# Two-operand VectorE instructions in SCALAR_TENSOR_TENSOR form, and new queue orders, banks and dummy products, in an eight-core decoder kernel

## The chip, the cores and the metric

One program runs on all 8 cores of one Trainium2 chip, without talk between the cores. The metric is the device time of the slowest core in microseconds. Each core has TensorE (PE in the profile, its weight loads PEld), VectorE (DVE), ScalarE (ACT), GpSimd (POOL) and SyncE (SP, here only the queue of the DMAs). Each engine works its own list of instructions off in order, and semaphores tie the lists together.

## What is computed

Two decoder layers over x (4 x 256 x 256) and a context (4 x 256 x 64), all in float32. After each of six blocks x is replaced by layernorm(x + block(x)):

```
x = LN(x + mamba(x))          # gate, conv of 4 taps, 16 states: h = exp(dt*A)*h + dt*B*hs, y = sum C*h
x = LN(x + gram_attn(x, ctx)) # scores x @ gram, LN over columns with gamma and beta, softmax
x = LN(x + moe0(x))           # shared MLP 352 wide, 8 experts x 176, softmax scores, the best 2 kept
x = LN(x + hgrn(x))           # i = silu(Wi x)*sigmoid(-Wf x), a = sigmoid(Wf x), h = a*h + i, rms, gate
x = LN(x + graph(ctx, x))     # sim = Q K^T, the top 76 of each row kept, sigmoid, symmetrised, mixed with x
x = LN(x + moe1(x))           # 8 experts x 128, best 2 by softmax, shared MLP 256 wide
```

The router of moe0, which the change touches, is: scores = softmax(x Wr), the largest two kept, the others zero.

## The kernel before, in words

Each pair of cores shares one of the four sequences. A core owns 128 rows and also computes the 128 rows before them, since the state recurrences run along the sequence. So there are two units of work, HIST (u = 0) and OWN (u = 1). HIST goes as far as the first hgrn scan; OWN goes to the end.

The work is cut into steps (stage, unit, k), in eight chains named by one letter each: p (projection, convolution and step size of HIST), q (the same of OWN), g (gate), a (the graph block's mask: `adj` steps; 10 rounds of MAX8 and MATCH_REPLACE8 on each of two row tiles, L1168 and L1171), s (the scans: for each of 16 states of a unit ScalarE makes dA = exp(dt*A) with four ACTIVATEs at L951, GpSimd makes dt*B*hs at L571, VectorE scans 512 columns at L1218, and TensorE transposes the result at L605 in the step after), e (the sums over states: with ScalarE and TensorE at L962 and L795, with VectorE at L1233, or, in OWN, with GpSimd at L584 and TensorE at L790), 0 (layer 0 of HIST behind the scan) and 1 (the same of OWN, then hgrn and layer 1).

ORDER holds one string of letters for each of the four engines. Each letter stands for the next step of its chain, and an engine's instructions are written in exactly that order; a letter whose step has nothing for that engine does nothing there. BANK gives the PSUM bank of each product in TensorE's order. WARM gives how many dummy products with a zero tile (L616 and L781) TensorE makes ahead of a named product; in the scan stage they lie ahead of a transpose.

Which instructions the change touches: `rnmx` at L1045, the router's `sc` (L1050), `top2` (L1053) and `wf` (L1055), `dsc` (L1065, L1066), `wfb` (L1076), `du` (L1149), `sg` (L1249), `er` (L1274), `es2` (L1277) and `q` (L1311). rnmx, sc, top2, wf, er, es2, du and sg come once for each unit, the others once. `link` makes VectorE wait until the instruction just written has ended, since the next one reads it. All tiles named here lie in SBUF.

GpSimd's queue in the scan of OWN is, for each state, one L571 of 128 x 512, one small addition of the carried state (L576), for five states one L584 of 128 x 512, and the square roots (L524, a power) that the layer norms of HIST need in between.

## Time and profile before

| | |
|---|---|
| three runs | 164.4, 164.4, 163.88 us; median 164.4 |
| the profiled execution | 162.81 us, of it a span of 161.0 us on the slowest core (160.3 to 161.0 on the eight) |
| granted TensorE clock, mean of a core | 0.993 to 0.996 |
| busy: PE, DVE, ACT, POOL | 143.6, 119.2, 90.7, 60.1 us |
| costliest groups | ACT dA L951 38.8 us, DVE scan L1218 37.9 us, POOL L571 36.9 us |
| DMA | 16.16 MB, 35.4% of 16 engines' span |

Busy time is that of one execution on one core. A group of instructions has its count, its busy time and the mean of one. "Idle before" is the time in which the engine did nothing just ahead of the group, with what ended it. Instructions of VectorE overlap a little: the next starts before the one before has ended, so from start to start it is some 0.08 us less than the duration of one.

### The profile page before, as it was taken

The page shows a single profiled execution, that of the slowest core. Times are in us where ns is not written, and L with a number is a line of the kernel's source. Part 1 is how long each engine was busy: PE and PEld are TensorE (multiplying, and loading weights), DVE is VectorE, ACT ScalarE, POOL GpSimd, SP SyncE. Part 2 cuts the span into 40 slices and gives each one's busy share as a digit, 9 for nine tenths or more (in the row PEclk, how much of TensorE's full clock was granted, in tenths as well). Part 3 has the DMA queues.
Part 4 walks back from the last instruction along what each step waited for, and adds up shares of the span by engine and source line. Part 5 has one row for each costly group of instructions (what it writes and reads, how often), then busy time and mean ns, then how long its engine had stood idle before and what let it go on. Part 6 is the DMA issues. An engine that isn't in the chain of part 4 may idle for free.

```text
span 161.0 us, 2519 instructions; the slowest of 8 cores (160.3 to 161.0 us)
## 1 busy us (share of the span) xinstructions
PE 143.6 (89%) x786; PEld 108.2 (67%) x786; DVE 119.2 (74%) x280; ACT 90.7 (56%) x231; POOL 60.1 (37%) x103
## 2 busy tenths in 40 slices
PE   7998999989998799769969989999999986799980
PEld 7995977765746665625557667875678886654860
DVE  0059169899999999999999968978995585742312
ACT  3055589999999989977986524435331231031400
POOL 1004026996989699879851011100011101200001
PEclk9999999999999999999999999999999999999998
DMA  4791188595999990000000799500000000000000
GB/s 103 178 282 32 25 100 293 37 234 96 286 330 298 314 350 26 0 2 0 0 2 0 188 271 313 211 0 0 0 6 0 0 0 4 0 0 0 0 0 33
DMA packets 9102, 16.16 MB, mean 100 GB/s; under 512 B 1025, under 2 KB 5889, under 8 KB 8706
## 3 DMA queue, kind: packets, MB, share of 16 engines
q1 hardware_dynamic: 9090, 16.02, 35.4%
q8 instruction: 6, 0.10, 0.3%
q14 instruction: 6, 0.05, 0.1%
HBM read 15.85 MB, written 0.16 MB: 99 GB/s over the span
## 4 chain that ended last, share of the span: by engine, by line
PE 51%; DVE 19%; issue 15%; ACT 12%; POOL 1%; POOLq 0%; DVEq 0%; ACTq 0%
PE work L634 8%; DVE scan_space L1218 8%; ACT dA L951 6%; PE dA L634 6%; PE h_bank L634 6%; PE h_bank L616 4%; PE h_bank L675 4%; PE work L675 4%; PE h_bank L605 3%; PE y_bank L795 2%; PE y_bank L634 2%; ACT hc L962 2%; PE y_bank L790 2%; DVE bst L1011 2%; PE work L605 1%
## 5 line engine op out<-in xcount | busy, mean ns | idle before, releaser
L951 ACT ACTIVATE dA<-dts,a_neg 128x127 f32<-128x127 f32 x128 | 38.8, 356 | 2.0 <-DVE scan_space L1218 2.0
L571 POOL TENSOR_TENSOR scan_space<-du,scan_space 128x512 f32<-128x512 f32 x29 | 36.9, 1271 | 7.0 <-DVE du L1149 6.9
L1218 DVE TENSOR_TENSOR_SCAN scan_space<-dA,scan_space 128x512 f32<-128x512 f32 x32 | 37.9, 1213 | 1.2 <-ACT dA L951 1.0
L524 POOL TENSOR_TENSOR roots<-variances,mhalf 128x1 f32<-128x1 f32 x11 | 6.1, 553 | 60.3 <-DVE variances L1024 51.5
L605 PE MATMUL h_bank<-ident,scan_space 128*128 128x128 f32 x108 | 16.2, 275 | 3.7 <-DVE scan_space L1218 2.9
L605 PEld LDWEIGHTS h_bank<-ident,scan_space 128*128 128x128 f32 x108 | 12.4, 141 | 9.9 <-issue 7.3
L795 PE MATMUL y_bank<-hc,ident 128*128 128x512 f32 x30 | 15.4, 600 | 1.0 <-ACT hc L962 0.9
L1122 DVE SCALAR_TENSOR_TENSOR cv<-h_bank,channel,cv 128x128 f32<-128x128 f32 (+3 forms) x12 | 3.3, 342 | 9.6 <-ACT cv L894 9.6
L962 ACT ACTIVATE hc<-h_bank,c_cols 128x512 f32<-128x512 f32 x15 | 10.0, 675 | 0.2 <-PE h_bank L605 0.2
L616 PE MATMUL h_bank<-warmth 128*128 128x128 f32 x52 | 8.8, 343 | 1.0 <-POOL warmth L526 1.0
L616 PEld LDWEIGHTS h_bank<-warmth 128*128 128x128 f32 x52 | 8.5, 256 | 1.0 <-POOL warmth L526 1.0
L1233 DVE SCALAR_TENSOR_TENSOR acc<-h_bank,c_cols,acc 128x512 f32<-128x512 f32 x10 | 7.4, 736 | 0.4 <-PE h_bank L605 0.3
L1168 DVE MAX8 m<-wk 128x8 f32<-128x256 f32 x18 | 7.5, 418 | 0.0
L634 PE MATMUL work<-wg,xsT 128*128 128x352 f32 (+1 forms) x20 | 6.9, 466 | 0.6 <-ACT xsT L845 0.6
L584 POOL TENSOR_TENSOR scan_space<-scan_space,c_rows 128x512 f32<-128x512 f32 x5 | 6.3, 1269 | 1.7 <-DVE scan_space L1218 1.7
L1171 DVE MATCH_REPLACE8 wk<-m,wk 128x256 f32<-128x256 f32 x16 | 6.5, 409 | 0.0
L675 PE MATMUL h_bank<-wd,h_t 128*128 128x256 f32 x28 | 6.5, 379 | 0.0
L675 PE MATMUL work<-wd,h_t 128*128 128x256 f32 x28 | 6.4, 379 | 0.0
L795 PEld LDWEIGHTS y_bank<-hc,ident 128*128 128x128 f32 x30 | 4.7, 190 | 2.2 <-ACT hc L962 1.5
L870 ACT ACTIVATE h_tok<-work,roots 128x352 f32<-128x352 f32 (+2 forms) x7 | 3.8, 561 | 3.9 <-PE work L634 3.8
L790 PEld LDWEIGHTS y_bank<-half_ident,scan_space 128*128 128x128 f32 x40 | 5.1, 192 | 1.2 <-POOL scan_space L584 0.5
L634 PE MATMUL work<-wu,xsT 128*128 128x352 f32 x16 | 5.5, 464 | 0.3 <-DVE sg L1244 0.3
(281 smaller groups left out, 298.4 us busy)
## 6 DMA issues: line engine op xcount, KB each, us to landing
wu<-in_wu SPq DMA_DIRECT2D x5, 352.0 KB, 11.2
scan_space<-b_dram SPq DMA_DIRECT2D x6, 256.0 KB, 6.3
wd<-in_wd SPq DMA_DIRECT2D x4, 384.0 KB, 11.7
wg<-in_wg SPq DMA_DIRECT2D x4, 352.0 KB, 10.6
scan_space<-in_wg SPq DMA_DIRECT2D x1, 1280.0 KB, 9.1
scan_space<-in_wu SPq DMA_DIRECT2D x1, 1280.0 KB, 12.6
scan_space<-in_wd SPq DMA_DIRECT2D x1, 1280.0 KB, 15.2
w_in<-in_w_in SPq DMA_DIRECT2D x2, 256.0 KB, 3.4
```

Source lines behind the costliest of these rows:

```text
L571: gp.tensor_tensor(tile, du[:, u], b_rows[:, u, k:k + 1, :].to_broadcast([P, ET, P]), ALU.mult).then_inc(s["dbu_ready"], 1)
L605: return nc.tensor.transpose(dst, src, ident[:, :])
L616: mm(work[i][:, 0:P], warmth[:, :], warmth[:, :], start=True, stop=True)
L634: last = mm(t[:, col:col + width], lhs(c), rhs(c), start=(c == 0), stop=(c == depth - 1))
L675: last = mm(t[:, 0:H], h_t[lay][u][:, i, :], w[:, j, :], start=(i == 0), stop=(i == f.k_tiles - 1))
L790: last = mm(y_bank[:, e * P:(e + 1) * P], st[:, (u * N + k) % ST_RING, e, :], half_ident[:, :], start=False, stop=(k == last_y[u] and e == ...
L795: last = mm(y_bank[:, :], ident[:, :], hc[:, (hc_at[u, k] - 1) % HC_RING, :], start=False, stop=(k == last_y[u]))
L951: last = A(dA[i % DA_RING][:, t, 1:P], dts[:, u, t, 1:P], ACT.Exp, scale=a_neg[:, t, k:k + 1])
L962: A(hc[:, (at - 1) % HC_RING, :], h_bank[(turned_at[u, n] - 1) % H_BANKS][:, :], ACT.Copy, scale=c_cols[:, u, n:n + 1]).then_inc(s["hc_don ...
L1168: kept[lt] = mark(V.max(out=m8[:, lt, :], in_=src[:, lt, :]))
L1218: V.tensor_tensor_scan(st[:, i % ST_RING].rearrange("p t l -> p (t l)"), dA[i % DA_RING].rearrange("p t l -> p (t l)"), dbu[:, i % DBU_RIN ...
L1233: V.scalar_tensor_tensor(out=acc[:, u], in0=h, scalar=cn, in1=acc[:, u], op0=ALU.mult, op1=ALU.add).then_inc(s["acc_done"], 1)
```

## The change

The new helper `both(dst, a, b, op)` writes (a * 1.0) op b as one SCALAR_TENSOR_TENSOR, where a TENSOR_TENSOR a op b stood. It is used for rnmx, wf, dsc, wfb, du, sg, er, es2 and q. `top2` is no longer a copy of two columns but the maximum of them with themselves, through the same helper. `sc` was a TENSOR_SCALAR with two scalars of one column each; the second is now a tensor of 8 columns with step zero. The order of all four engines, the banks and the table of dummy products are new. The counts of instructions other than dummy products are the same.

```diff
@@ ORDER: all four strings new (pe, dve, act, pool)
-BANK = [int(c) for c in "6754126165752021021221022021037256514064376721403504731075305676340561734526313175"]
+BANK = [int(c) for c in "5134650526170621210200210120142756527103607143216231250251027170361602421562016717"]
 WARM = {
-    ('adjT', 0): 1,
+    ('G0_1', 0): 1,
+    ('T0_1', 0): 1,
     ('bb', 0): 2,
-    ('cT', 0): 2,
-    ('gate', 0): 2,
+    ('cT', 1): 4,
     ('hid0', 0): 18,
     ('hid1', 0): 4,
+    ('kv', 0): 1,
     ('logit1', 1): 3,
-    ('scan', 0, 1): 1,
-    ('scan', 0, 10): 3,
-    ('scan', 0, 16): 4,
-    ('scan', 0, 2): 2,
-    ('scan', 0, 4): 3,
-    ('scan', 0, 7): 1,
-    ('scan', 0, 9): 1,
-    ('scan', 1, 6): 3,
-    ('sim', 0): 3,
-    ('ss', 1): 6,
-    ('x5T', 1): 12,
-    ('yT', 0): 2,
+    ('mamba', 0): 3,
+    ('mamba', 1): 1,
+    ('scan', 0, 11): 2,
+    ('scan', 0, 12): 1,
+    ('scan', 0, 16): 2,
+    ('scan', 0, 3): 2,
+    ('scan', 0, 5): 4,
+    ('scan', 0, 8): 5,
+    ('scan', 1, 1): 2,
+    ('scan', 1, 6): 1,
+    ('sim', 0): 1,
+    ('ss', 1): 8,
+    ('x5T', 1): 13,
+    ('z', 1): 5,
 }
+            def both(dst, a, b, op):
+
+                return V.scalar_tensor_tensor(out=dst, in0=a, scalar=1.0, in1=b, op0=ALU.mult, op1=op)
...
-                    V.tensor_tensor(rnmx[u][:, :], rmx[u][:, :], rs, ALU.mult).then_inc(su["nmx_ready"][u], 1)
+                    both(rnmx[u][:, :], rmx[u][:, :], rs, ALU.mult).then_inc(su["nmx_ready"][u], 1)
...
-                    link(V.tensor_scalar(sc[u][:, :], exr[u][:, :], rri[u][:, 0:1],
-                                         root_at(roots, "xat0", 3, u) if SILU[u] else quad[u][:, 0:1], ALU.mult, ALU.mult))
+                    once = (root_at(roots, "xat0", 3, u) if SILU[u] else quad[u][:, 0:1]).to_broadcast([P, F0.experts])
+                    link(V.scalar_tensor_tensor(out=sc[u][:, :], in0=exr[u][:, :], scalar=rri[u][:, 0:1], in1=once, op0=ALU.mult,
+                                                op1=ALU.mult))
                     link(V.max(out=t8[u][:, :], in_=sc[u][:, :]))
-                    link(V.tensor_copy(top2[u][:, 0:2], t8[u][:, 0:2]))
+                    link(both(top2[u][:, 0:2], t8[u][:, 0:2], t8[u][:, 0:2], ALU.max))
                     link(V.match_replace(out=rest[u][:, :], in_to_replace=top2[u][:, :], in_values=sc[u][:, :], imm_value=0.0))
-                    link(V.tensor_tensor(wf[u][:, :], sc[u][:, :], rest[u][:, :], ALU.subtract))
+                    link(both(wf[u][:, :], sc[u][:, :], rest[u][:, :], ALU.subtract))
...
-                    V.tensor_tensor(du[:, u], dts[:, u], hs[:, :, lo:hi], ALU.mult).then_inc(s["du_ready"], 1)
+                    both(du[:, u], dts[:, u], hs[:, :, lo:hi], ALU.mult).then_inc(s["du_ready"], 1)
...
-                    V.tensor_tensor(sg[:, u], acc[:, u], sg[:, u], ALU.mult).then_inc(su["yg_ready"][u], 1)
+                    both(sg[:, u], acc[:, u], sg[:, u], ALU.mult).then_inc(su["yg_ready"][u], 1)
...
-                    link(V.tensor_tensor(er[u][:, :], es[u][:, :], root_at(roots, "out", 4, u), ALU.mult))
+                    link(both(er[u][:, :], es[u][:, :], root_at(roots, "out", 4, u), ALU.mult))
...
-                    e2 = mark(V.tensor_tensor(es2[u][:, :], es[u][:, :], es[u][:, :], ALU.mult))
+                    e2 = mark(both(es2[u][:, :], es[u][:, :], es[u][:, :], ALU.mult))
```

dsc, wfb and q are changed in the same way. Written out as steps, the new orders move these around the stages that the prediction speaks of:

- VectorE: before the last scan of OWN stood two rounds of the mask (one before the eighth scan of HIST, one before rnmx of HIST); now one stands there, between the thirteenth and the fourteenth scan of OWN. Three rounds now stand in a row between the products U1 and U2 of HIST's moe0. dts and du of OWN come before the fifth scan of HIST instead of before the tenth. The first scan of OWN stands before sg of HIST instead of behind it. The twelfth scan of OWN stands before rnmx, and the elementwise product U0 behind the fourteenth scan.
- ScalarE: the evacuation `gram`, and the tanh of `sim`, stand in the scan of OWN instead of before it; the fourteenth dA of OWN stands before the first Silu of moe0 instead of behind it.
- TensorE: the products of OWN for z and the transposed C stand before the first transposes of the scan instead of behind the fourth, and its dt, B and C products directly behind HIST's z. From HIST's product G0_2 to the end the order is nearly the same; the product `mamba` of OWN now stands before G0_3 instead of behind it.
- GpSimd: the same instructions before the last L571, with the one L584 of the eleventh state of OWN behind the fourteenth L571 instead of before the thirteenth.

## Rows read from the trace of the kernel before

**Rows 1.** The page: busy tenths in 40 slices of 4.0 us
```profile
PE   7998999989998799769969989999999986799980
...
DVE  0059169899999999999999968978995585742312
```

**Rows 2.** Windows: stretch, length, each engine's busy time, clock, DMA share, GB/s
```profile
22.50:53.80 31.30, 29.18 (x176) 21.02 (x175) 30.07 (x37) 30.67 (x92) 25.96 (x40) 1.00 0.85 220
53.80:81.80 28.00, 22.72 (x110) 14.70 (x111) 27.05 (x47) 24.40 (x69) 23.93 (x34) 1.00 0.24 85
81.80:89.50 7.70, 7.69 (x44) 5.78 (x44) 7.33 (x10) 5.66 (x13) 1.60 (x3) 1.00 0.01 1
89.50:126.00 36.50, 35.98 (x163) 27.09 (x163) 29.43 (x105) 12.94 (x25) 3.11 (x6) 1.00 0.35 109
```

**Rows 3.** Timeline, VectorE, 69 to 86 us: start, duration, engine, line
```profile
69.45 0.88 DVE L1277 TENSOR_TENSOR es<-es 128x1 f32<-128x1 f32 x1
...
74.79 1.08 DVE L1045 TENSOR_TENSOR rnmx<-rmx,roots 128x1 f32<-128x1 f32 x1
...
77.69 1.15 DVE L1050 TENSOR_SCALAR sc<-exr,rri,roots 128x8 f32<-128x8 f32 x1
...
79.09 0.17 DVE L1053 COPY top<-t 128x2 f32<-128x2 f32 x1
...
79.56 0.85 DVE L1055 TENSOR_TENSOR wf<-sc,rest 128x8 f32<-128x8 f32 x1
...
85.23 1.22 DVE L1218 TENSOR_TENSOR_SCAN scan_space<-dA,scan_space 128x512 f32<-128x512 f32 x1 [0.19 <-ACT dA L951]
```

**Rows 4.** Timeline, GpSimd, 69 to 82 us
```profile
69.04 1.27 POOL L571 TENSOR_TENSOR scan_space<-du,scan_space 128x512 f32<-128x512 f32 x1
...
74.58 1.27 POOL L584 TENSOR_TENSOR scan_space<-scan_space,c_rows 128x512 f32<-128x512 f32 x1
...
77.56 1.27 POOL L571 TENSOR_TENSOR scan_space<-du,scan_space 128x512 f32<-128x512 f32 x1
...
79.11 1.27 POOL L571 TENSOR_TENSOR scan_space<-du,scan_space 128x512 f32<-128x512 f32 x1
...
80.67 1.26 POOL L571 TENSOR_TENSOR scan_space<-du,scan_space 128x512 f32<-128x512 f32 x1
```

**Rows 5.** Timeline, VectorE, 102 to 110 us, the same lines in OWN
```profile
102.61 0.15 DVE L1277 TENSOR_TENSOR es<-es 128x1 f32<-128x1 f32 x1
...
107.63 0.16 DVE L1045 TENSOR_TENSOR rnmx<-rmx,roots 128x1 f32<-128x1 f32 x1
...
108.75 0.29 DVE L1050 TENSOR_SCALAR sc<-exr,rri,roots 128x8 f32<-128x8 f32 x1
...
109.75 0.17 DVE L1055 TENSOR_TENSOR wf<-sc,rest 128x8 f32<-128x8 f32 x1
```

**Rows 6.** Single lines: count, duration in ns as least/median/most, first and last start
```profile
L576 POOL TENSOR_TENSOR scan_space<-scan_space,carry x16: 198/199/653, 48.0 to 82.1; 128x4 f32<-128x4 f32 x16
L1249 DVE TENSOR_TENSOR sg<-acc,sg x2: 692/692/692, 53.1 to 88.7; 128x512 f32<-128x512 f32 x2
L1021 DVE SCALAR_TENSOR_TENSOR variances<-es,mv x2: 159/159/159, 71.0 to 103.5; 128x1 f32<-128x1 f32 x2
L1187 DVE SCALAR_TENSOR_TENSOR wk<-th,wk x1: 681/681/681, 122.5 to 122.5; 128x512 f32<-128x512 f32 x1
```

**Rows 7.** Timeline, VectorE, 34 to 36 us: a round, and what follows it
```profile
34.87 0.42 DVE L1168 MAX8 m<-sim 128x8 f32<-128x256 f32 x1
...
35.72 0.74 DVE L1233 SCALAR_TENSOR_TENSOR acc<-h_bank,c_cols,acc 128x512 f32<-128x512 f32 x1
```

**Rows 8.** Timeline, ScalarE, 51 us
```profile
51.00 0.59 ACT L845 ACTIVATE gram<-work 128x512 f32<-128x512 f32 x1
...
51.57 0.63 ACT L933 ACTIVATE th<-sim 128x512 f32<-128x512 f32 x1
```

**Rows 9.** Timeline, TensorE, 136 us: 12 dummy products, two records each
```profile
136.50 2.84 PE L616 MATMUL y_bank<-warmth 128*128 128x128 f32 x24
```

30 lines of the change are left out of this document (15 added, 15 removed).

## The prediction, made before the changed kernel was run

> **What bounds the kernel now.** I read the busy slices first, then the windows, then the chain of waits, and last the timelines. The slices [rows 1] show two shapes: VectorE at 9 from about 36 to 92 us, and TensorE at 9 almost everywhere, although part of its early busy time is dummy products. The windows [rows 2] separate them. From 22.5 to 53.8 us ScalarE (30.67 of 31.3) and VectorE (30.07) are both full. From 53.8 to 81.8 VectorE is full (27.05 of 28.0), while TensorE has 5.3 us of air, GpSimd 4.1 and ScalarE 3.6. From 81.8 to 126 TensorE is full (7.69 of 7.7, then 35.98 of 36.5) and VectorE has 7.1 us of air in the last 36.5. Behind 126 there is one dependent chain through hgrn and moe1. So VectorE's time before 81.8 us sets the start of a TensorE stretch whose length is fixed by its products, and what is saved on VectorE before 81.8 comes through to the end.
>
> **Instructions that take six times their time.** Four instructions of VectorE on one or eight columns, all in HIST's part, are long [rows 3], and the same lines in OWN's part are short [rows 5]: es2 0.88 against 0.15, rnmx 1.08 against 0.16, sc 1.15 against 0.29, wf 0.85 against 0.17. The GpSimd timeline of the same time [rows 4] says why. es2 ends at 69.45 + 0.88 = 70.33, the GpSimd product that began before it at 69.04 + 1.27 = 70.31. rnmx: 75.87 and 75.85. sc: 78.84 and 78.83. wf: 80.41 and 80.38. In OWN's part GpSimd has no such products. Each of the four sat out the GpSimd product that was running when it began. It works the other way too: the small addition of GpSimd takes 199 ns in the middle and 653 once [rows 6], and that one began at 53.24, inside the 692 ns of sg that began at 53.15.
>
> **What the new form saves.** If a SCALAR_TENSOR_TENSOR doesn't sit out GpSimd, the saving is 0.73 + 0.92 + 0.86 + 0.68 = 3.19 us [rows 3, 5]. sc on eight columns also gets cheaper: 0.29 with two column scalars, 0.17 for wf on eight columns [rows 5], so 0.12 us. Both lie in the stretch where VectorE is full. The other instructions of the change have no GpSimd work beside them, or (du, sg) make GpSimd wait rather than wait themselves. Their own time stays: a 512-column SCALAR_TENSOR_TENSOR with both operands in SBUF took 681 ns, the TENSOR_TENSOR sg 692 [rows 6]. On one column it took 159 ns against 150 to 160 [rows 5, 6]. What GpSimd wins by no longer waiting for sg is 0.45 us, on an engine with 4.1 us of air: nothing for the end.
>
> **Does the form matter?** The trace doesn't show it. The instructions in this form with two SBUF tensors have no GpSimd product beside them: L1021 at 71.0 lies between GpSimd's products, L1187 at 122.5 behind all of them [rows 6]. Forms with one operand in PSUM run beside GpSimd at full speed (L1233 took 0.74 us at 35.72 [rows 7]), but that is a difference of place as much as of form. So the cost of the new form beside GpSimd is bounded from both sides: no wait (159 ns, L1021), or the same wait as now (0.68 to 0.92 us each). I take no wait. What speaks for it is that the four waits came with two different instructions, a TENSOR_TENSOR and a TENSOR_SCALAR with a single tensor operand (sc), so that two tensors in SBUF are not what they share. It is a weak reason, hence the rivals below.
>
> The Trainium skill, page "SBUF — State Buffer", section "Who interferes with whom", says that a VectorE instruction with two SBUF inputs contends with a GpSimd instruction that reads SBUF, whichever starts second being blocked for the whole of the other. The waits in the rows agree with it, and it speaks of inputs, not of forms. By it the new form would wait as the old one did, and the saving would be 0 instead of 3.19 us.
>
> **The orders.** Before OWN's last scan VectorE now has one round of the mask instead of two. From start to start a round with its replacement takes 35.72 - 34.87 = 0.85 us [rows 7]. ScalarE loses two items from its full stretch before 53.8: gram, 51.57 - 51.00 = 0.57 us, and the tanh of sim, 0.63 [rows 8]. So the full pair of engines before 53.8 loses 0.85 and 1.2 us of work. The earlier step size of OWN is the same work at another place. On TensorE it puts z and the transposed C, with 9 dummies, ahead of the first transposes. A dummy is 2.84 / 12 = 0.24 us [rows 9]. There TensorE has air only in that it made dummies anyway, and the transposes come some 2 us later than now. The scan four states on is the first to need the first one, about 4 us later. Bounds of all this: 1.2 gained, 0.5 lost. I take 0.6 gained, nearer the row of the round than the lower end, since something is late behind each removed item.
>
> Moving the twelfth scan ahead of rnmx, the fourteenth dA ahead of the first Silu, and U0 behind the fourteenth scan removes nothing. It keeps VectorE in scans while ScalarE loads tables; so I count it as what lets the 3.3 us through, at no gain of its own. Without it ScalarE would hold back part.
>
> The round that is moved out, and the three in a row between U1 and U2, fall in the stretch of 36.5 us where VectorE has 7.1 us of air [rows 2], and cost nothing while the product mamba of OWN isn't ready. If that cover is gone, the price is one round, 0.85 us. TensorE in its full stretch gets two dummies more (T0_1 of HIST, mamba of OWN) and one less (adjT): 0.24 us lost. One dummy more before x5T and two before ss end while TensorE waits for VectorE anyway. The banks are paired with the order. A wrong bank would show as a wait for a reader; none is priced. The DMAs are the same and in the same order; the 1280 KB loads of layer 1 start once the last state is transposed, so earlier, and are wanted far later.
>
> **What is late next.** GpSimd's last 512-column product ends at 80.67 + 1.26 = 81.93 [rows 4] and its scan begins at 85.23 [rows 3], 3.3 us later. With 3.3 us off VectorE the two arrive together. GpSimd itself moves forward with the scans that free its buffers, and has 4.1 us of air. TensorE would be busy 22.7 of 24.7 us before its full stretch [rows 2]. So all three come close to level, and the saving is near the most that this stage can give.
>
> **Sum.** 3.19 + 0.12 + 0.6 - 0.24 = 3.67, say 3.7 us. Against the profiled execution: 162.81 - 3.7 = 159.1, of which the span 161.0 gives 157.3. The three runs have a median of 164.4, 1.6 us above the profiled one; against them the prediction is 164.4 - 3.7 = 160.7 us. The forecast's own range is 159.1 to 162.2: the orders gain up to 1.2 and some air elsewhere goes too, or 1.5 of the saving is lost in the stage that is level.
>
> **The rivals.**
>
> *The other engines take over.* VectorE's saving comes, but the table loads of ScalarE, GpSimd's products or TensorE's transposes end last before 81.8, and half is lost. For it: the level arrivals above. Against it: each has air of 3.6 us or more in the stretch. Time: 164.4 - 1.9 = 162.5.
>
> *The new form waits too.* This is the skill's rule as a mechanism of this kernel: same waits, other form. Only the orders remain, 0.6 - 0.24 = 0.4 us: 164.0. For it: every wait in the rows has operands in SBUF alone. Against it: the one-tensor sc waited as well, so the number of tensors isn't the test.
>
> *It waits, and more of them do* (slower). In HIST's part six instructions then have two SBUF tensors while GpSimd is nearly without a gap: er, es2, rnmx, sc, top2 and wf. The copy that is top2 now took 0.17 us at 79.09, just before a product began [rows 3, 4]. The four waits average 3.19 / 4 = 0.80 us. Six of them are 4.8 us, 1.6 more than now, less the 0.4 of the orders: 164.4 + 1.2 = 165.6. It decides from about 4.1 us of waits in all. Against it: between the products that end at 78.83 and begin at 79.11 are 0.28 us with one small addition in them [rows 4], so an instruction of 0.16 us can meet a gap, as that copy did.
>
> **How the numbers follow.** Chances: forecast 0.58; other engines 0.16; waits too 0.16; waits and more 0.10. Under 0.3% (0.5 us) a measurement of this kernel can't tell from no change. Faster: 0.57 of the forecast, 0.16 of the second, 0.05 of the third: 0.78. Same: 0.01 and 0.08 of the forecast and the third, 0.01 of the last: 0.10. Slower: 0.03 and 0.09: 0.12. The range of 158.9 to 164.2 holds the forecast's range, the second case and two thirds of the third; the last is left out.
>
> **What would show it.** Right: in the changed profile es2, rnmx, sc and wf of HIST take 0.15 to 0.2 us although a GpSimd product covers them; the last scan ends near 82.7 instead of 86.45; the stretch from there to the end is as long as now (74.6 us) within 0.5. No small addition or other GpSimd instruction is long beside sg or du. Wrong in the first step: one of them ends together with a GpSimd product. Wrong in the second: VectorE's idle time before scans grows, ended by dA or by L571. Wrong in the third: TensorE waits for VectorE between 80 and 122 us, or its granted clock, 1.00 (2.4 GHz) in all stretches up to 126 us [rows 2], falls in one of them.

## The result and the profile after

The changed kernel took 167.75 us (median of 4 runs, 167.43 to 168.76), the kernel before 164.23 us in the same series: a ratio of 1.0228, 95% interval 1.0179 to 1.0276. It is slower by 2.3% where 2.2% faster was predicted. The prediction of 160.7 us was wrong, and the range (158.9 to 164.2) did not hold the time. Executions in which one die ran slower, or which took over 1.5% more than the fastest of the same kernel, are left out of every ratio below, so that a median and its ratio need not match.

The eight cores, which stood within 0.7 us of each other before, are now 4 us apart: span and mean granted TensorE clock of some of them.

```profile
core 1: 162.0 us, clock 0.998
...
core 5: 166.1 us, clock 0.973
...
core 7: 166.0 us, clock 0.973
```

Two things have to be told apart here: what every core lost, and what cores of a lower clock lost on top. Core 1 shows the first alone. Its timeline of VectorE corresponds to [rows 3] (columns: start, duration, engine, line of the new kernel; L1011 is the helper `both`):

```profile
64.79 0.71 DVE L1024 SCALAR_TENSOR_TENSOR variances<-variances,mv 128x1 f32<-128x1 f32 x1
...
70.80 1.12 DVE L1011 SCALAR_TENSOR_TENSOR es<-es 128x1 f32<-128x1 f32 x1
...
76.08 0.34 DVE L1011 SCALAR_TENSOR_TENSOR rnmx<-rmx,roots 128x1 f32<-128x1 f32 x1
...
77.13 0.86 DVE L1058 SCALAR_TENSOR_TENSOR sc<-exr,rri,roots 128x8 f32<-128x8 f32 x1
...
78.23 0.98 DVE L1011 SCALAR_TENSOR_TENSOR top<-t 128x2 f32<-128x2 f32 x1
...
79.51 1.26 DVE L1011 SCALAR_TENSOR_TENSOR wf<-sc,rest 128x8 f32<-128x8 f32 x1
```

GpSimd in the same time, which corresponds to [rows 4]:

```profile
64.22 1.27 POOL L574 TENSOR_TENSOR scan_space<-du,scan_space 128x512 f32<-128x512 f32 x1
...
70.65 1.27 POOL L574 TENSOR_TENSOR scan_space<-du,scan_space 128x512 f32<-128x512 f32 x1
...
75.13 1.27 POOL L574 TENSOR_TENSOR scan_space<-du,scan_space 128x512 f32<-128x512 f32 x1
...
76.69 1.27 POOL L587 TENSOR_TENSOR scan_space<-scan_space,c_rows 128x512 f32<-128x512 f32 x1
77.92 1.27 POOL L574 TENSOR_TENSOR scan_space<-du,scan_space 128x512 f32<-128x512 f32 x1
...
79.48 1.27 POOL L574 TENSOR_TENSOR scan_space<-du,scan_space 128x512 f32<-128x512 f32 x1
```

The sums are the same kind as before. es2 ends at 71.92, the product at 71.92. rnmx at 76.42, the product at 76.40. sc at 77.99, the product at 77.96. top2 at 79.21, the product at 79.19. wf at 80.77, the product at 80.75. So the new form waits. Two instructions wait that did not before: top2 (0.98 instead of 0.17 us [rows 3]) and the variances at L1024, which had this form all along (they end at 65.50, the product at 65.49). In OWN, where no product runs, the same lines are short again, as in [rows 5]; sc in its new form takes 0.23 instead of 0.29:

```profile
103.56 0.15 DVE L1011 SCALAR_TENSOR_TENSOR es<-es 128x1 f32<-128x1 f32 x1
...
109.52 0.23 DVE L1058 SCALAR_TENSOR_TENSOR sc<-exr,rri,roots 128x8 f32<-128x8 f32 x1
...
109.99 0.16 DVE L1011 SCALAR_TENSOR_TENSOR top<-t 128x2 f32<-128x2 f32 x1
```

Over their times in OWN the six operations and the variances wait 0.97 + 0.18 + 0.63 + 0.82 + 1.09 + 0.05 (er) + 0.55 = 4.3 us, where the four before waited 3.19.

The second place is the start of the scans. The same view, the rows of VectorE from 23 to 47 us before which it stood idle (in brackets: how long, and what ended it):

```profile
26.80 2.39 DVE L1226 TENSOR_TENSOR_SCAN scan_space<-dA,scan_space 128x512 f32<-128x512 f32 x2 [0.55 <-ACT dA L954]
29.90 0.75 DVE L1238 TENSOR_SCALAR acc<-h_bank,c_cols 128x512 f32<-128x512 f32 x1 [0.71 <-PE h_bank L608]
...
34.69 1.22 DVE L1226 TENSOR_TENSOR_SCAN scan_space<-dA,scan_space 128x512 f32<-128x512 f32 x1 [0.47 <-ACT dA L954]
...
40.85 2.39 DVE L1226 TENSOR_TENSOR_SCAN scan_space<-dA,scan_space 128x512 f32<-128x512 f32 x2 [0.29 <-ACT dA L954]
...
46.66 0.75 DVE L1241 SCALAR_TENSOR_TENSOR acc<-h_bank,c_cols,acc 128x512 f32<-128x512 f32 x1 [0.37 <-PE h_bank L608]
```

That is 2.4 us of idle time up to 54.1 us, where the stretch had 0.84 us before (0.51 and 0.33). TensorE and ScalarE at 28 to 30 us say what VectorE waited for:

```profile
28.70 1.09 PE L608 MATMUL h_bank<-ident,scan_space 128*128 128x128 f32 x8
```

```profile
29.45 0.69 ACT L965 ACTIVATE hc<-h_bank,c_cols 128x512 f32<-128x512 f32 x1 [0.89 <-PE h_bank L608]
```

The first transposes of a state come at 28.70, 5.36 us behind the first scan (23.34), where they came 1.85 us behind it (24.22 and 26.07). The first hc of ScalarE waits for them, with the dA behind it on its queue, and so do the first sums of VectorE.

The windows of core 1 correspond to [rows 2]; the stretches end at the same events.

```profile
23.30:54.10 30.80, 28.71 (x167) 20.25 (x167) 28.30 (x32) 29.00 (x84) 23.95 (x40) 1.00 0.85 253
...
81.80:89.80 8.00, 6.33 (x33) 4.32 (x34) 7.73 (x13) 4.92 (x11) 1.27 (x1) 1.00 0.02 2
89.80:127.00 37.20, 37.10 (x169) 28.06 (x168) 31.04 (x109) 13.31 (x27) 3.11 (x6) 1.00 0.31 107
```

From 81.8 to 89.8 us TensorE is busy for 6.33 of 8.00 us, where it was for 7.69 of 7.70: it waits for the later scans of VectorE. Behind that it is full, as before.

I measure from the first scan, since the load before it ends up to 1 us earlier or later from execution to execution. From there to the end of the last scan it took 62.23 us before (24.22 to 86.45) and takes 64.19 now (23.34 to 87.53). From there to the end of the span it is 74.55 before and 74.5 now. So core 1 lost 1.96 us, all of it before the last scan's end.

What the slower cores lost besides goes with the granted clock. The page (core 5) shows it in its slices of 4.15 us, and the windows of core 5 show it closer (the third number from the end is the clock):

```profile
PEclk9999969999999999999999998899999999999996
```

```profile
16.00:20.00 4.00, 4.00 (x30) 3.47 (x29) 0.59 (x3) 2.80 (x5) 0.00 (x0) 1.00 0.02 5
20.00:24.00 4.00, 4.00 (x21) 3.17 (x21) 2.74 (x8) 2.08 (x7) 0.67 (x1) 0.57 0.69 126
```

TensorE was full from 14 us on, after 0.71 us of idle time; still the clock was at its lower level, 1.2 GHz, for most of 20 to 24 us. The fall takes (1 - 0.57) x 4 = 1.7 us from TensorE around the first scans, on cores 0, 5 and 7 of this execution. On these three the last scan ends 65.2 to 65.3 us behind the first one, 1.0 to 1.2 later than on core 1.

The two eights at 99 to 107 us are a clock of 0.81. Six of the eight cores have such a stretch at 99 to 117 us, and on them the time from the last scan to the end is 75.8 to 76.9 us instead of 74.4. In the profiled execution of the kernel before no core has one. In the runs below most cores have one, at 145 to 169 us, with the old orders and with the new ones, and it is worth 1.4 to 2.0 us there. So part of the 3.5 us between the two medians can be this stretch and not the change; whether the change calls it up isn't shown.

### The profile page after: what moved, and what is told of

Its sections match the earlier page's. It is cut to its first block, busy times and chain, and to the rows that moved or that the text cites. A ratio compares the mean times of both kernels' runs of the same rounds, so it can differ in the third digit from the quotient of the medians.

```text
span 166.1 us, 2567 instructions; the slowest of 8 cores (162.0 to 166.1 us)
## 1 busy us (share of the span) xinstructions
PE 149.7 (90%) x808; PEld 113.3 (68%) x808; DVE 120.6 (73%) x280; ACT 90.1 (54%) x231; POOL 59.4 (36%) x103
## 4 chain that ended last, share of the span: by engine, by line
PE 50%; issue 15%; DVE 14%; ACT 11%; POOL 8%; POOLq 0%; DVEq 0%; ACTq 0%
PE work L637 12%; ACT dA L954 7%; PE h_bank L637 6%; PE h_bank L619 5%; PE dA L637 4%; PE y_bank L678 4%; POOL scan_space L574 4%; PE work L678 4%; DVE scan_space L1226 3%; PE h_bank L608 2%; ACT hc L965 2%; PE work L608 2%; PE work L619 2%; POOL scan_space L587 1%; DVE acc L1241 1%
## 5 line engine op out<-in xcount | busy, mean ns | idle before, releaser
L637 PE MATMUL work<-wu,xsT 128*128 128x352 f32 x32 | 10.8, 459 | 0.0
L619 PE MATMUL h_bank<-warmth 128*128 128x128 f32 x52 | 9.5, 351 | 1.0 <-POOL warmth L529 1.0
L619 PEld LDWEIGHTS h_bank<-warmth 128*128 128x128 f32 x52 | 8.8, 262 | 1.2 <-POOL warmth L529 1.0
L1130 DVE SCALAR_TENSOR_TENSOR cv<-h_bank,channel,cv 128x127 f32<-128x127 f32 (+2 forms) x6 | 1.6, 343 | 9.8 <-ACT cv L897 9.8
L848 ACT ACTIVATE h_t<-work 128x384 f32<-128x384 f32 (+2 forms) x9 | 4.3, 477 | 7.9 <-PE work L608 7.9
L637 PEld LDWEIGHTS work<-wu,xsT 128*128 128x128 f32 x32 | 6.0, 190 | 3.5 <-issue 0.5
L619 PE MATMUL work<-warmth 128*128 128x128 f32 x52 | 7.4, 281 | 0.0
L678 PE MATMUL y_bank<-wd,h_t 128*128 128x256 f32 x28 | 7.2, 407 | 0.0
L784 PEld LDWEIGHTS h_bank<-warmth 128*128 128x128 f32 x38 | 5.1, 191 | 2.9 <-ACT hc L965 1.2
L619 PEld LDWEIGHTS work<-warmth 128*128 128x128 f32 x52 | 6.6, 195 | 0.4 <-issue 0.4
```

Of the source, the lines that this page charges most:

```text
L619: mm(work[i][:, 0:P], warmth[:, :], warmth[:, :], start=True, stop=True)
L637: last = mm(t[:, col:col + width], lhs(c), rhs(c), start=(c == 0), stop=(c == depth - 1))
L678: last = mm(t[:, 0:H], h_t[lay][u][:, i, :], w[:, j, :], start=(i == 0), stop=(i == f.k_tiles - 1))
```

## The experiments

Times are medians; each ratio is against the kernel before on the same chip, which took 165.0 to 165.4 us there. Stretches are from the start of the first scan, on a core whose clock stayed up to the last scan. In the expectations "group 0" is HIST, "the own block" is OWN, and "the gate's product" is `sg` of HIST (L1249 of the kernel before).

### One part of the change at a time

New orders, banks and dummies with the old forms:

```diff
-                    both(rnmx[u][:, :], rmx[u][:, :], rs, ALU.mult).then_inc(su["nmx_ready"][u], 1)
+                    V.tensor_tensor(rnmx[u][:, :], rmx[u][:, :], rs, ALU.mult).then_inc(su["nmx_ready"][u], 1)
...
-                    link(both(top2[u][:, 0:2], t8[u][:, 0:2], t8[u][:, 0:2], ALU.max))
+                    link(V.tensor_copy(top2[u][:, 0:2], t8[u][:, 0:2]))
...
```

That is the changed kernel with every `both` taken back, and sc too.

> The new orders, banks and dummy products with the old instruction forms. Theory A (the clock: TensorE's new list, not the forms, makes the granted clock fall at 20 us and near 100 us): 3 us or more slower than before, several cores with a mean clock under 0.99, falls at the same two places as in the changed kernel. Theory B (the forms: six instructions instead of four sit out a GpSimd product in HIST's router, 5.0 us of waits against 3.2): close to before or faster, the clock as before. Where A holds, the waits of es2, rnmx, sc and wf still differ from before's only by where they fall against GpSimd's products.

Measured: 166.66 us, ratio 1.0121 (1.0043 to 1.0199); 64.23 us to the end of the last scan, as in the changed kernel. No core of its profiled execution fell near 20 us, and the loss is little more than half of the 3 us that the theory of the clock had asked for. The old forms wait as long as the new ones at these places: es2 1.13, sc 0.87, the copy 0.98, wf 1.26 us.

The forms alone: the kernel before with the hunks of the change that use `both`, and that of sc; ORDER, BANK and WARM stay.

```diff
-                    V.tensor_tensor(rnmx[u][:, :], rmx[u][:, :], rs, ALU.mult).then_inc(su["nmx_ready"][u], 1)
+                    both(rnmx[u][:, :], rmx[u][:, :], rs, ALU.mult).then_inc(su["nmx_ready"][u], 1)
...
```

> The new instruction forms alone, in the old orders, banks and dummy products. Rule that two SBUF inputs wait whatever the form: es2, rnmx, sc and wf stay at 0.7 to 1.2 us and end together with a GpSimd product, top2 can join them; time within 1 us of before, if anything slower by up to 1 us. If the form had helped: each of the four 0.16 to 0.2 us and 2 to 3 us faster. Clock theory A: the clock of all cores stays at 0.993 or more.

Measured: 165.0 us, ratio 1.0001 (0.9987 to 1.0015); 62.2 us to the end of the last scan. VectorE and one of the products beside it:

```profile
68.56 0.88 DVE L1008 SCALAR_TENSOR_TENSOR es<-es 128x1 f32<-128x1 f32 x1
...
73.91 1.08 DVE L1008 SCALAR_TENSOR_TENSOR rnmx<-rmx,roots 128x1 f32<-128x1 f32 x1
...
76.80 1.15 DVE L1055 SCALAR_TENSOR_TENSOR sc<-exr,rri,roots 128x8 f32<-128x8 f32 x1
...
78.65 0.87 DVE L1008 SCALAR_TENSOR_TENSOR wf<-sc,rest 128x8 f32<-128x8 f32 x1
```

```profile
68.15 1.27 POOL L571 TENSOR_TENSOR scan_space<-du,scan_space 128x512 f32<-128x512 f32 x1
```

The durations are those of [rows 3] to 0.02 us. The form changes nothing; the whole loss belongs to orders, banks and dummies.

The changed kernel with the whole old WARM table, and the kernel before with the whole new one, as these lines stand in the diff of the change:

```diff
-    ('z', 1): 5,
-    ('cT', 1): 4,
+    ('cT', 0): 2,
...
```

> The changed kernel with the table of dummy products of the kernel before. If it is the new table that lets the clock fall: no fall to 0.5 near 20 us, and a time near 164 to 165 us. If it is the new order of the real products: the falls stay, and the time stays near 167 to 168 us.

> The kernel before with the new table of dummy products alone. If the table lets the clock fall: several cores under 0.99 and 2 us or more slower. If the order of the real products is needed for it: the clock of all cores at 0.99 or more, time within 0.7 us of before.

Measured: 166.96 us (ratio 1.0118, 1.0095 to 1.0140), no fall of the clock near 20 us on any core, 64.2 us to the end of the last scan; and 169.66 us (ratio 1.0339, 1.0245 to 1.0433), with falls at 20 to 28 us on six of eight cores, worth 1.7 us of TensorE on three and 3.4 on three, and 65.7 us to the end of the last scan on a core without a fall. So the old table takes the falls away but not the lost 2 us. The new table in the old order brings falls and, on a core without one, costs 3.4 us up to the last scan; its nine dummies at z and the transposed C then lie in the middle of the scans, which is a likely reason, not one tried apart.

The changed kernel once more, unedited, on the chip of the next runs:

> The changed kernel once more, to stand beside the next one on the same chip. By what was found so far: 2 to 4 us slower than before; on some cores the granted clock falls to 0.5 near 20 to 24 us, which costs such a core 1.6 us.

Measured: 166.8, 167.2 and 168.4 us, ratio 1.0153 (1.0061 to 1.0244). One of eight cores fell near 20 us. How many fall differs from execution to execution; the loss up to the last scan does not (64.2 us again).

### The clock

The table of before has two dummies ahead of HIST's transposed C and three ahead of its similarity, at 19 to 21 us. The new table has none and one. Putting them back:

```diff
+    ('cT', 0): 2,
-    ('sim', 0): 1,
+    ('sim', 0): 3,
```

> The changed kernel with four dummy products put back where it dropped them, two ahead of the transposed C of HIST and two more ahead of sim. If their loss lets the clock fall near 20 us: no such fall on any core and the median 1 to 1.7 us below the changed kernel's. If the fall has another cause (the real products moved there): falls as often as before, and no gain.

Measured: 168.0 and 168.3 us. No core falls, but nothing is gained: the transposes come at 30.75, 6.24 us behind the first scan, and the idle time of VectorE in the first stage grows from 2.4 to 3.3 us.

The opposite, in the kernel before:

```diff
-    ('cT', 0): 2,
-    ('sim', 0): 3,
+    ('sim', 0): 1,
```

> The kernel before with four dummy products fewer: the two in front of the first round's C transposes are gone and the three in front of the similarity of group 0 are one. Orders, banks and forms are those of before. Theory A (these entries keep the granted clock up where the first scans begin): the clock falls to about 0.5 at 20 to 24 us on some cores in a part of the executions, as in the kernel after, and the slowest core gives 1.5 to 2 us back: ratio 1.008 to 1.013. Rival (it is the shape of the new order of the products that lets the clock fall, and these four only fill idle time): no fall near 20 us, the time within 0.3% of before.

Measured: 166.89 us, ratio 1.0056 (1.0010 to 1.0101); of ten runs seven took 166.7 to 167.3 us and three 165.2 to 165.3. The ratio leaves out four of the seven; against the 165.1 us of before, the seven are 1.0 to 1.3% slower and the three are the same. In the profile seven of eight cores fall between 20 and 27 us. Core 1 and core 5 of it, windows:

```profile
20.00:27.00 7.00, 7.00 (x25) 5.06 (x24) 5.74 (x11) 4.58 (x13) 2.55 (x3) 0.52 0.76 214
```

```profile
20.00:27.00 7.00, 5.86 (x43) 4.63 (x42) 6.16 (x8) 6.71 (x22) 3.14 (x5) 1.00 0.81 128
```

The core that keeps its clock has 43 records of products in the time in which the other has 25, and 1.1 us of air besides. The fall takes (1 - 0.52) x 7 = 3.4 us from TensorE. The last scan ends 61.9 us behind the first one on core 5, 64.3 on core 1, and 63.3 on the cores with the shorter fall; with the four dummies it is 62.2 on every core. So the four cost 0.3 us where the clock stays up, and save 1.0 to 2.0 where it would have fallen. Four dummies of 0.24 us [rows 9] hold the falls off: of the seven profiled executions without these two entries six had a core that fell at 19 to 28 us, of the eleven with them none (three of those had falls at other places, 42 us and later).

### Why the new orders lose 2 us

First each half of the program in the new orders, the other in the old ones, with old forms and dummies. The halves meet behind the scans and sums of HIST; whatever stood between these and belongs to the second half (rounds of the mask, gram) comes behind the seam. The strings of ORDER, not shown, are put together in the same way as BANK. The old first half with the new second one:

```diff
-BANK = [int(c) for c in "6754126165752021021221022021037256514064376721403504731075305676340561734526313175"]
+BANK = [int(c) for c in "6754126165752021020200210120142756527103607143216231250251027170361602421562016717"]
...
```

> All steps up to the scans and sums of HIST in the old order and banks, everything behind them in the new order and banks; old instruction forms and dummy products. If the new orders lose their 1.8 us in the first scan stage: from the first scan to sg of HIST 28.9 us as before (30.7 in the changed kernel), and a time within 0.5 us of before. If the loss lies in how the later stages are ordered: 1 to 2 us slower than before.

The new first half with the old second one:

```diff
-BANK = [int(c) for c in "6754126165752021021221022021037256514064376721403504731075305676340561734526313175"]
+BANK = [int(c) for c in "5134650526170621211221022021037256514064376721403504731075305676340561734526313175"]
...
```

> The complement of the run with the old first stage: the new order and the new banks up to the scans and sums of group 0, the old order and banks from there, old forms and old dummies. Theory A (the loss of the new orders is split between both stretches): the transposes of z and C come over 4 us behind the first scan and the gate's product of group 0 1 to 1.8 us later than in before (28.9 us behind the first scan), the last scan ends 0.7 to 1.5 us later than the 62.2 of before, ratio 1.004 to 1.010. Rival (all of it comes from the first stretch, and the old first stretch only lost time in the other hybrid at the seam): the last scan ends 1.9 us later, ratio 1.012. Second rival (all of it from the rest): within 0.3% of before.

Measured: 166.3 us in two runs, and 63.54 us to the end of the last scan (+1.31); 166.39 us, ratio 1.0081 (1.0059 to 1.0103), and 63.59 us (+1.36). Each half loses. Together that is 2.67 us, 0.7 more than the 1.96 of the whole, so the halves don't simply add, and no run has the seam alone. The first hybrid had been expected to lose almost nothing up to the gate's product, and it lost 1.0 us up to there: 1.2 of a scan of OWN moved ahead and 0.76 of new idle time, less the round of the mask. The new idle time is one wait at the very place where that round stood [rows 7]:

```profile
34.94 0.75 DVE L1233 SCALAR_TENSOR_TENSOR acc<-h_bank,c_cols,acc 128x512 f32<-128x512 f32 x1 [0.75 <-PE h_bank L605]
```

The round had covered 0.74 us of waiting for transposes. Taken out, its 0.85 us gave back some 0.1 in this hybrid.

Adding up VectorE's records against the kernel before gives the account, in us:

| kernel | to the last scan's end | idle time | router and variances | one round less | sum |
|---|---|---|---|---|---|
| changed kernel | +1.96 | +1.84 | +1.06 | -0.83 | +2.07 |
| old first half | +1.31 | +1.36 | +0.83 | -0.83 | +1.36 |
| new first half | +1.36 | +1.32 | 0 | 0 | +1.32 |
| ten fewer (below) | +0.68 | +0.31 | +1.02 | -0.83 | +0.50 |

The router's column in the changed kernel is L1024 +0.55, er +0.07, es2 +0.25, rnmx -0.74, sc -0.29, top2 +0.81, wf +0.41. The new orders put these instructions at other moments against the products: rnmx meets the tail of one, top2 meets a whole one.

For the idle time the suspect was TensorE's queue, which has OWN's z and transposed C with nine dummies ahead of the first transposes. Ten dummies out there, in the kernel with new orders and old forms:

```diff
-    ('cT', 1): 4,
-    ('sim', 0): 1,
-    ('z', 1): 5,
```

> The new orders, banks and dummies with the old forms, and ten dummy products fewer: the five and four in front of z and the transposed C of the own block and the one in front of the similarity of group 0. They stand ahead of the first transposes of the states on TensorE's queue, as records of 1.38, 1.06 and 0.4 us. Theory A (the first scans' consumers wait for TensorE's late transposes): the first transposes come about 2.6 us behind the first scan where the new orders have 5.35 and before 1.85, the idle time of VectorE from the first scan to the gate's product of group 0 falls from 2.36 us to 0.8 to 1.3, and that stretch from 31.4 us to 30.3, so 1 us comes off on each core whose granted clock stays up; the cores may fall to about 0.5 of the clock near 20 us, which costs them 1.7 us. Rival (the idle time comes from the order of VectorE, ScalarE and GpSimd): the transposes come earlier, the idle time stays within 0.3 us of 2.36 and the stretch at 31.1 us or more.

Measured: ratio 1.0038 (1.0008 to 1.0068); four cores fell at 19 to 24 us. Core 7, whose clock stayed up, begins with its first transposes:

```profile
26.52 0.66 PE L605 MATMUL h_bank<-ident,scan_space 128*128 128x128 f32 x4 [0.16 <-DVE scan_space L1155]
```

and VectorE waited only here:

```profile
33.63 1.22 DVE L1218 TENSOR_TENSOR_SCAN scan_space<-dA,scan_space 128x512 f32<-128x512 f32 x1 [0.19 <-ACT dA L951]
...
39.80 2.39 DVE L1218 TENSOR_TENSOR_SCAN scan_space<-dA,scan_space 128x512 f32<-128x512 f32 x2 [0.29 <-ACT dA L951]
...
45.60 0.75 DVE L1233 SCALAR_TENSOR_TENSOR acc<-h_bank,c_cols,acc 128x512 f32<-128x512 f32 x1 [0.37 <-PE h_bank L605]
```

Its first scan is at 23.55 and its last one ends 62.9 us behind it: ten dummies fewer give back 1.3 of the 1.96 us. With the runs of two entries back and of the old dummies this makes a table:

| kernel | transposes behind the first scan | idle time of VectorE to the gate's product | that stretch |
|---|---|---|---|
| before | 1.85 us | 0.84 us | 29.62 us |
| ten fewer | 2.97 | 0.86 | 30.11 |
| changed kernel, old dummies | 4.14 | 2.17 | 31.24 |
| changed kernel | 5.36 | 2.38 | 31.37 |
| two entries back | 6.24 | 3.29 | 32.33 |

The first waits (0.55, 0.71 and most of 0.47) are gone with the ten dummies. That dummies ahead of the transposes make the new idle time is shown: first transposes at 2.97 us cost nothing, the next 2.4 us cost 1.5, and the 0.9 after that cost 0.9. The time of the first transposes isn't all of it: with the old table they come at 4.14 and the idle time is nearly that of the changed kernel, 0.84 us of it one wait of a scan for later transposes, at 45.7 us. The dummies of the old table stand at other transposes of the scans; which of them makes that wait was not tried.

Two runs were meant to say which engine's order carries which loss, and could not. One left VectorE's order old in the new first half (the diff is against that hybrid). The other gave only VectorE the new order in the second half (its second line, against before), but the other three engines have their old steps put together at the seam, so their strings are not those of before either:

```diff
-        "ppppppqppepqpqsqppqpsspsseqessseesesssseesseeeseesesgeaaaaas00sss00s0eseeessee0s0es0e00essa00gs0es0",
+        "pppppappspqqpaepqpppaspssesqsssaeeeeesqsqessesseeeessesesgeas00sss00s0eseeessee0s0es0e00essa00gs0es0",
```

> New orders of TensorE, ScalarE and GpSimd with their banks up to the scans and sums of group 0, VectorE's order there as in before, everything behind it, the forms and the dummies as in before. With VectorE's new order too, this hybrid had a stretch from the first scan to the gate's product of 30.98 us and a ratio of 1.0081, before 29.62 us. Theory A (TensorE's order with the two projections of the own block put first carries the loss): 30.5 to 31.5 us again, ratio 1.005 to 1.010. Rival (VectorE's new order of scans, sums and the quads beside them carries it): under 29.9 us and within 0.3% of before.

```diff
-        "e0eessesee10010a0a1001a0a00111a0110aaas0111a11a00a111a111aa10a0a10111111aaa1110a110001a0111111111111",
+        "0eesesee010100aaa0101010a0011a01101aaasa1011101a11a10a011a10a1a101aaa1101a0111aa11100a10111111111111",
```

> The kernel before with VectorE's new order behind the scans and sums of group 0, the other three engines in their old orders, old forms and dummies. With all four orders new behind that point the last scan ended 1.3 us later against the first one. Theory A (the loss there is VectorE's: a scan or a round of the masks put at another place shifts the phase of the router's small operations against the GpSimd products, so that the copy of the two largest and one operation of the variances wait too): the end of the last scan comes 63.2 to 63.6 us behind the first scan (before 62.2), with the copy at 0.9 us or more; ratio 1.005 to 1.009. Rival (it comes from the order of the GpSimd products or of ScalarE): 62.0 to 62.5 us, within 0.3% of before.

Measured: 170.31 us (ratio 1.0303) and 172.35 us (ratio 1.0437), more than any of the whole orders. In the first the sums of VectorE, now earlier in its queue than TensorE delivers, wait 2.02, 0.75 and 1.49 us for transposes; in the second a scan waits 4.78 us for a product that TensorE has later in its order. One order taken out of a set of four measures how badly it fits the other three, not what it costs in its own set. Which engine's order moved the router against the products stays open.

### What makes a small instruction wait

One-column operations with a single tensor input and a scalar pointer, and sc on nine columns, since an odd width might escape the wait; all else as before:

```diff
-    V.tensor_tensor(rnmx[u][:, :], rmx[u][:, :], rs, ALU.mult)
+    V.tensor_scalar(rnmx[u][:, :], rmx[u][:, :], rs, None, ALU.mult)
-    e2 = mark(V.tensor_tensor(es2[u][:, :], es[u][:, :], es[u][:, :], ALU.mult))
+    e2 = mark(V.tensor_scalar(es2[u][:, :], es[u][:, :], es[u][:, 0:1], None, ALU.mult))
...
```

er is changed likewise, and exr and sc are one column wider.

> The kernel before, with rnmx, er and es2 as TENSOR_SCALAR on one column with one of the operands as its column scalar, and sc on 9 columns instead of 8. If the wait goes with a second tensor in SBUF, or with an even number of columns in a one-tensor instruction: rnmx and es2 0.16 us and sc 0.3 us in HIST too, beside a GpSimd product, 2.5 us off VectorE there, and the last scan ends 1.5 to 2.5 us earlier; the time 1 to 2.5 us below before. If every short instruction waits: no change. If the other engines take over: the waits gone and under 1 us gained.

Measured: 163.01 us, ratio 0.9871 (0.9840 to 0.9901), 1.3% faster than before. VectorE, and the products that it met:

```profile
68.44 0.21 DVE L1278 TENSOR_SCALAR es<-es 128x1 f32<-128x1 f32 x1
...
73.11 0.21 DVE L1046 TENSOR_SCALAR rnmx<-rmx,roots 128x1 f32<-128x1 f32 x1
...
75.14 0.48 DVE L1051 TENSOR_SCALAR sc<-exr,rri,roots 128x9 f32<-128x9 f32 x1
```

```profile
67.98 1.27 POOL L572 TENSOR_TENSOR scan_space<-du,scan_space 128x512 f32<-128x512 f32 x1
...
72.91 1.28 POOL L585 TENSOR_TENSOR scan_space<-scan_space,c_rows 128x512 f32<-128x512 f32 x1
...
74.33 1.27 POOL L572 TENSOR_TENSOR scan_space<-du,scan_space 128x512 f32<-128x512 f32 x1
```

es2 and rnmx lie wholly inside a product and take 0.21 us. sc ends at 75.62, the product at 75.60: it still waits, only shorter, as it began later inside the product. The last scan ends 60.07 us behind the first one, 2.16 us earlier than before; es2, rnmx and sc gave 0.67 + 0.87 + 0.67 = 2.21.

The kernel before had an instruction of this kind beside a product all along, a TENSOR_SCALAR of one column with constants (a row of VectorE, a row of GpSimd):

```profile
58.73 0.15 DVE L1024 TENSOR_SCALAR variances<-mv 128x1 f32<-128x1 f32 x1
```

```profile
58.08 1.27 POOL L571 TENSOR_TENSOR scan_space<-du,scan_space 128x512 f32<-128x512 f32 x1
```

It ends at 58.88, the product at 59.35, and it did not wait. In all the profiled executions of this document and on all cores, I counted the instructions that began inside a 512-column product with more than 0.33 us of it left. All 246 of one column with two tensors ran on to the product's end, and none of the 192 TENSOR_SCALAR of one column did. sc, the two columns of top2, and wf waited in each of 351 cases. MAX8 on the eight columns of sc never did (64 cases), so eight columns in SBUF do not make an instruction wait by themselves.

sc on eight columns again, and then with its input in every other column, where ScalarE's exponential also writes it so:

```diff
-    V.tensor_scalar(sc[u][:, :], exr[u][:, :], rri[u][:, 0:1], ...)
+    V.tensor_scalar(sc[u][:, 0:8], exr[u][:, 0:8], rri[u][:, 0:1], ...)
```

> The kernel that beat before by 1.3%, with one thing put back: sc is computed on 8 columns and not on 9 (TENSOR_SCALAR with two pointers, as in before). Theory A (what makes a small operation wait for a GpSimd product is an even width, not the number of its tensors): sc waits up to the end of the product beside it again, 0.9 to 1.2 us where the nine columns took 0.48, and about 0.6 us of the 2.4 gained goes: 163.5 to 163.9. Rival (sc did not wait for the width, but because it came right behind the freed ones or by its two pointers): sc stays at 0.3 to 0.5 us and the time at 163.0, within 0.2 us.

```diff
-    V.tensor_scalar(sc[u][:, 0:8], exr[u][:, 0:8], rri[u][:, 0:1], ...)
+    V.tensor_scalar(sc[u][:, 0:8], exr[u][:, 0:16:2], rri[u][:, 0:1], ...)
```

> The kernel with the one-column forms and sc on 8 columns (ratio 0.9873), with one thing changed: the exponentials that sc reads lie in every other column, so its input has a stride of two. In that kernel sc took 0.49 us where it alone takes 0.29 and ended with the GpSimd product beside it, the copy of the two largest and the difference wf wait too when they fall beside one. Theory A (an operation of several adjacent columns from SBUF to SBUF waits for the port, one with a stride does not): sc takes 0.28 to 0.32 us in group 0 though a product runs beside it, time within 0.3% of 162.8. Rival (every operation of more than one column with SBUF in and out waits, whatever its stride): sc ends with the product again, 0.4 us or more.

Measured: 162.82 us (ratio 0.9873, 0.9856 to 0.9891) and 163.04 us (0.9851, 0.9807 to 0.9895), no different from nine columns. With eight columns sc took 0.48 to 0.49 us and ended with its product. With a stride of two (a row of VectorE, a row of GpSimd):

```profile
76.01 0.48 DVE L1050 TENSOR_SCALAR sc<-exr,rri,roots 128x8 f32<-128x8 f32 x1
```

```profile
75.19 1.27 POOL L571 TENSOR_TENSOR scan_space<-du,scan_space 128x512 f32<-128x512 f32 x1
```

76.49 against 76.46: it waits. Neither nine columns in place of eight nor the stride takes the wait away.

The free forms of the first of these kernels in the new orders, with the new banks and dummies:

```diff
-                    V.tensor_tensor(rnmx[u][:, :], rmx[u][:, :], rs, ALU.mult).then_inc(su["nmx_ready"][u], 1)
+                    V.tensor_scalar(rnmx[u][:, :], rmx[u][:, :], rs, None, ALU.mult).then_inc(su["nmx_ready"][u], 1)
...
```

> The new orders, banks and dummies with the one-tensor forms for the four router operations (rnmx, er and es2 as one-column TENSOR_SCALAR, sc on nine columns), which took 2.4 us from the kernel before; the other operations in their old forms. Theory A (VectorE is the bound up to the first product stretch under either order): the same 2 to 2.4 us come off the 166.7 to 167.8 of the new orders, so 164.5 to 165.7, and the time from the first scan to the end of the last one is 62.0 us where the new orders alone have 64.2. Rival (under the new orders TensorE's chain to the first scans and the wait for the C transposes set the time, and VectorE has slack): under 0.8 us comes off, ratio 1.01 or more against before.

Measured: 166.23 us, ratio 1.0075 (1.0050 to 1.0100), 63.50 us to the end of the last scan. Only 0.7 of 2.2 us comes off:

```profile
71.99 0.21 DVE L1281 TENSOR_SCALAR es<-es 128x1 f32<-128x1 f32 x1
...
76.39 0.21 DVE L1049 TENSOR_SCALAR rnmx<-rmx,roots 128x1 f32<-128x1 f32 x1
...
77.32 1.19 DVE L1054 TENSOR_SCALAR sc<-exr,rri,roots 128x9 f32<-128x9 f32 x1
...
78.74 0.98 DVE L1057 COPY top<-t 128x2 f32<-128x2 f32 x1
...
80.03 1.26 DVE L1059 TENSOR_TENSOR wf<-sc,rest 128x8 f32<-128x8 f32 x1
```

es2 gave 0.92, rnmx 0.13, and sc took 0.32 back, because it now met nearly a whole product instead of two thirds. That is 0.73 less. Of the rival's figures the gain came out (under 0.8 us), the ratio of 1.01 or more did not, and its reason, slack of VectorE, is not what the rows show. They show a chain of instructions that wait for one product after the other: what one no longer waits, the next may.

## Why the prediction was wrong

**What bounds the kernel: right.** VectorE's time before 81.8 us does come through: 2.16 us off it made the kernel 2.1 us faster, with TensorE's stretch as long as before. With that much off, no other engine took over, so the first rival is out as far as 2.2 us.

**Waits: read rightly.** All four ended with a GpSimd product, and in the changed kernel still do.

**"Does the form matter? ... I take no wait": this step failed**, worth 3.19 + 0.12 us of the sum. Forms alone gave nothing (ratio 1.0001), the end that the prediction called "the same wait as now". The reason for the choice was that sc, with a single tensor input, waited too. The fact was right and the inference wrong, since there are two ways into the same wait. With two tensors in SBUF an instruction waits in either form, at one column as at eight. With a single one, 8, 9 and 8 columns with a stride waited, the copy of two columns waited 0.81 us, and one column took 0.21 us inside a product. The first way is the one for which the prediction quoted the Trainium skill, and it fits es2, rnmx and wf, though not sc with its single tensor. The same section of the Trainium skill ("SBUF — State Buffer", "Who interferes with whom") has the second beside it: copies and tensor_scalar can take both ports for one tensor. The Trainium skill, page "VectorE: DVE Perf Modes", section "Mode 2×_2P — use both read ports for one tensor", asks for this that source and destination lie in SBUF and that the outermost dimension of more than one element is even, or equal on both sides. The runs agree: the widths that waited are all of that kind, and one column has no such dimension. What the prediction held against the rule was its second case, and L1024 of the kernel before (0.15 us at 58.73, inside a product) could have told it that a single tensor of one column is free. L1021, which the prediction rightly called undecided for want of a product beside it, has a neighbour of the same form (L1017, L1024 in the changed kernel) that met one here and waited 0.55 us. The 0.12 us for sc was 0.06.

**"I take 0.6 gained" for the orders: this step failed too,** and had the wrong sign: 2.0 us lost. The round was priced at 0.85 us, its own time; in the hybrid with the old first half 0.74 of it turned out to have covered a wait for transposes, so it was worth about 0.1 there. The delay of the transposes was put at "some 2 us later" against a need "about 4 us later". It was 3.5 us (5.36 - 1.85), and the first to need them was not the scan four states on but the first hc and the first sum, at 29 us; they cost 1.5 us of idle time, and taking the ten dummies out gave that back. The nine dummies (records of 1.38 and 1.06 us) were called free, as TensorE had made dummies there anyway. That a shift of phase makes the waits longer, +1.06 us, was not priced at all.

**Dummies -0.24: mis-sized.** Those in TensorE's full stretch cost nothing to be seen (74.55 and 74.5 us from the last scan to the end). The prediction did not look at what the removed ones at 20 us did. Without four of them the clock falls to 1.2 GHz near 20 us on some cores, which takes 1.7 or 3.4 us from TensorE and puts off the end of the last scan by 1.0 to 1.2 us in the changed kernel. The prediction named a fall of the clock as what would show it wrong, with no price. Its other sign for this step came out too: TensorE waits 2.2 us for scans between 80 and 90 us where it waited 1.3, which cost nothing beyond the late scans.

**The rivals.** The new form waits too: right in mechanism, and its 164.0 us is what the forms alone left of the sum; the orders it kept at +0.4. The slower rival named the waits rightly, top2 among them, and its point: it decides from 4.1 us, and 4.3 were measured. But the cause it gave was the form, and the runs show the phase: the plain copy waits 0.98 us just as well in the new orders. That its 165.6 us is the nearest of the four times is in part luck, since it kept the gain of 0.4 for the orders and had neither the idle time in the first stage nor the clock.

**Sum in retrospect**, on core 1: forms 0, the round -0.83, longer waits +1.06, idle time +1.84; together 2.07, measured 1.96. The medians differ by 3.5 us. On core 5, the slowest, the last scan ends another 1.2 us later against the first one, with the fall at 20 us, and the time behind it is 1.5 us longer, with the clock of 0.81 at 99 us. The first goes with the dummies that the change removes; whether the second does stays open, and the remaining 1.5 us of the medians is not split between them.

## What to carry to other kernels

Before a form is swapped to get rid of a wait, run one instruction of the new form beside the work that it waits for, or find in the trace one that has it, and look also for the instructions beside that work that do not wait; a counterexample to a rule ("this one has a single tensor and waits too") may be its second case. A dummy product has two prices, its own time where the path runs through TensorE's queue and the clock that it holds; both have to be looked at for each one that is added or removed. Small instructions that wait in a chain are worth what the last of them gets back, which depends on their phase against the other engine, so an order that is good in one version can be bad after half a microsecond is saved ahead of it.

## What was not expected of the hardware

- A VectorE instruction of one column costs 0.21 us beside a GpSimd product as TENSOR_SCALAR with a pointer. As TENSOR_TENSOR or SCALAR_TENSOR_TENSOR it costs what is left of the product, 0.34 to 1.13 us for es2 and rnmx (0.15 alone). With sc, which then began later in its product, that was 2.1 us in this kernel for three lines of code.
- A two-column copy waits for the rest of a product: 0.98 us for 0.17 us of work.
- The clock was at 1.2 GHz at 20 to 24 us though TensorE had been full since 14 us, on some cores and in some executions of one and the same program.
- Four dummies of 0.24 us decided whether TensorE lost 1.7 to 3.4 us to the lower clock, and the kernel 1.0 to 1.3%.
